# Moving tiles in SBUF so that the two operands of each matrix product start at chosen distances modulo 128 bytes

## The edit

Only places change; the instructions and their order are the same. By the sizes of the tiles and the rounding to 32 bytes, the starts modulo 128 are these (moving tile minus stationary tile, modulo 128):

| product | columns | matmuls | distance before | after |
|---|---|---|---|---|
| xT with W0 | 256 | 384 | 32 | 64 |
| nod with adj | 256 | 768 | 0 | 64 |
| fea with W1, W2 | 256 | 768 | 32 | 64 |
| alpha with h (s11) | 256 | 384 | 0, 32, 64, 96 by slot | 64 |
| adj with h, alpha with h (s2, s10) | 258 | 768 | 0, 32, 64, 96 by slot | 64 |
| fea with WA | 258 | 384 | 32 (hi), 64 (lo) | 64 |
| fea with WB | 512 | 384 | 96 | 0 |

The second half row of h and WA starts 258 floats behind the first, before and after, which adds 8 bytes to its distance. The tiles of statistics, two to six floats each, which had a tile per slot, become one tile with four adjacent parts.

```diff
+        def narrow(name, cols):
+            row = sb(name, [P, SLOTS * cols])
+            return [row[:, g * cols:(g + 1) * cols] for g in range(SLOTS)]
+
+        def mixed(tile):
+            return tile[:, 0:2 * ROW].rearrange("p (t f) -> p t f", t=2)[:, :, 0:FA]
+
+        ROW, H_COLS = FA, 544
         W0 = [sb(f"W0_{s}", [P, 2, F], FR) for s in ("hi", "lo")]
         W1 = [sb(f"W1_{s}", [P, 2, F], FR) for s in ("hi", "lo")]
         W2 = [sb(f"W2_{s}", [P, 2, F], FR) for s in ("hi", "lo")]
-        WA = [sb(f"WA_{s}", [P, 2, FA], FR) for s in ("hi", "lo")]
+        adj_hi, adj_lo = slots("adj_hi", C, FR), slots("adj_lo", C, FR)
+        alpha_hi, alpha_lo = slots("alpha_hi", C, FR), slots("alpha_lo", C, FR)
+        WA = [mixed(sb(f"WA_{s}", [P, H_COLS], FR)) for s in ("hi", "lo")]
+        xT_in = slots("xT_in", C)
...
+        P1 = slots("P1_", C)
+        half_line = sb("half_line", [P, 16])
+
+        xT_hi, xT_lo = slots("xT_hi", C, FR), slots("xT_lo", C, FR)
+        nod_hi, nod_lo = slots("nod_hi", C, FR), slots("nod_lo", C, FR)
+        fea_hi, fea_lo = slots("fea_hi", C, FR), slots("fea_lo", C, FR)
         WB = [sb(f"WB_{s}", [P, 2, 2 * F], FR) for s in ("hi", "lo")]
+        h_hi, h_lo = slots("h_hi", H_COLS, FR), slots("h_lo", H_COLS, FR)
+
+        P0 = slots("P0_", 2 * FA)
...
-        stats = [slots(f"stats{l}_", 6) for l in range(4)]
...
+        stats = [narrow(f"stats{l}_", 6) for l in range(4)]
...
-        def mixed(tile):
+        def wide(tile):
             return tile[:, :].rearrange("p (t f) -> p t f", t=2)
```

More of the change, by code:

```diff
@@ L60, in build @@
         W2 = [sb(f"W2_{s}", [P, 2, F], FR) for s in ("hi", "lo")]
-        WA = [sb(f"WA_{s}", [P, 2, FA], FR) for s in ("hi", "lo")]
+        adj_hi, adj_lo = slots("adj_hi", C, FR), slots("adj_lo", C, FR)
+        alpha_hi, alpha_lo = slots("alpha_hi", C, FR), slots("alpha_lo", C, FR)
+        WA = [mixed(sb(f"WA_{s}", [P, H_COLS], FR)) for s in ("hi", "lo")]
+        xT_in = slots("xT_in", C)
+        adj_in = slots("adj_in", C)
+        adj3_in = slots("adj3_in", C)
+        X0 = slots("X0_", C)
+        X1 = slots("X1_", C)
+        X2 = slots("X2_", C)
+        X3 = slots("X3_", C)
+        tmp = slots("tmp", C)
+        P1 = slots("P1_", C)
[3 more added lines that the diff above has]
+        fea_hi, fea_lo = slots("fea_hi", C, FR), slots("fea_lo", C, FR)
         WB = [sb(f"WB_{s}", [P, 2, 2 * F], FR) for s in ("hi", "lo")]
+        h_hi, h_lo = slots("h_hi", H_COLS, FR), slots("h_lo", H_COLS, FR)
+        P0 = slots("P0_", 2 * FA)
         b0_bc = sb("b0_bc", [P, F])
@@ L70, in build @@
         bv_sb = sb("bv_sb", [P, 2])
[L73 to L88, removed]
-        stats = [slots(f"stats{l}_", 6) for l in range(4)]
[L90 to L96, removed]
+        stats = [narrow(f"stats{l}_", 6) for l in range(4)]
+        nmean = [narrow(f"nmean{l}_", 2) for l in range(4)]
+        powin = [narrow(f"powin{l}_", 4) for l in range(4)]
+        rstd = [narrow(f"rstd{l}_", 4) for l in range(4)]
+        nmr = {l: narrow(f"nmr{l}_", 2) for l in (1, 2, 3)}
+        rinv = narrow("rinv", 2)
+        absum = narrow("absum", 2)
+        mask = narrow("mask", 2)
         X = [X0, X1, X2, X3]
@@ L374, in s9 @@
                     last = nc.tensor.transpose(ring[g][:, t * P:(t + 1) * P],
-                                               mixed(P0[g])[:, t, F + 1:FA].to_broadcast([P, P]), ident[:, :])
+                                               wide(P0[g])[:, t, F + 1:FA].to_broadcast([P, P]), ident[:, :])
                 last.then_inc(s9_done, 1)
@@ L633, in logits @@
                     last = nc.scalar.activation(tmp[g][:, t * N:(t + 1) * N], ring[g][:, 0:N], ACT.Identity,
-                                                bias=mixed(P0[g])[:, t, F:F + 1])
+                                                bias=wide(P0[g])[:, t, F:F + 1])
                 last.then_inc(s_ready, 1)
@@ L1268, in p0 @@
                 dve.wait_ge(s8a_done, count(g, k))
-                tt(mixed(P0[g]), pair[0][:, :, 0:FA], bk_bc[:, :].unsqueeze(1).to_broadcast([P, 2, FA]), ALU.add).then_inc(P0_ready, 1)
+                tt(wide(P0[g]), pair[0][:, :, 0:FA], bk_bc[:, :].unsqueeze(1).to_broadcast([P, 2, FA]), ALU.add).then_inc(P0_ready, 1)
             def leaky(g, k):
@@ L1293, in z3 @@
                     half = ring[g][:, t * F:(t + 1) * F]
-                    last = stt(half, half, rinv[g][:, t:t + 1], mixed(P0[g])[:, t, 0:F], ALU.mult, ALU.add)
+                    last = stt(half, half, rinv[g][:, t:t + 1], wide(P0[g])[:, t, 0:F], ALU.mult, ALU.add)
                 last.then_inc(z3_ready, 1)
```

## What the kernel has to compute

```python
def layer0(x, adj):  return (adj @ (x @ W + b)) / adj.sum(-1, keepdims=True)
def layer1(x, adj):  return relu((adj @ x) @ kernel1) * (x has a nonzero in the row)
def layer2(x, adj):
    Ah = adj + I; dh = rsqrt(Ah.sum(-1))
    return relu((dh[:, None] * Ah * dh[None, :]) @ x @ kernel2 + bias2)
def layer3(x, adj):
    Xw = x @ Wv + bv
    e = leaky_relu((Xw @ aw[:d])[None, :] + (Xw @ aw[d:])[:, None] + ab, 0.2)
    alpha = adj * exp(e);  T = alpha / (alpha.sum(-1, keepdims=True) + 1e-12)
    return relu(x @ Wk[0] + T @ x @ Wk[1] + T @ T @ x @ Wk[2] + bk.sum(0))
for layer in (layer0, layer1, layer2, layer3):
    x = layernorm(x + layer(x, adj))
```

## Where the time went without the edit

| what | value |
|---|---|
| median of three runs | 554.65 us |
| profiled execution | 554.8 us, span 552.9 us, mean granted clock 0.996 |
| PE busy (matmul) | 534.5 us (97%), 4064 instructions |
| PEld busy (weight load) | 510.8 us (92%) |
| DVE, POOL, ACT busy | 501.1 us (91%), 459.2 us (83%), 416.3 us (75%) |
| DMA | mean 81 GB/s, 24.9% of the engines' time on the main queue |

### Profiler output for the unedited kernel

The page is one execution under the profiler, slowest core; times in us unless marked ns, Lnnn a source line. Parts: engine busy times, 40 slices in busy tenths (PEclk is TensorE's granted clock), DMA queues, the critical chain, the costliest instruction groups (busy, mean ns, idle before and its releaser), DMA issues.

```text
span 552.9 us, 12273 instructions
## 1 busy us (share of the span) xinstructions
PE 534.5 (97%) x4064; PEld 510.8 (92%) x4064; DVE 501.1 (91%) x1223; ACT 416.3 (75%) x927; POOL 459.2 (83%) x574
## 2 busy tenths in 40 slices
PE   7899999999999999999999999999999999999984
PEld 6798999999999999999999999999999998999873
DVE  4998989989999889989899899998999988799887
ACT  5488788687976879677876978868797687965665
POOL 4899998989988899888989899897998889582454
PEclk9999999999999999999999999999999999999998
DMA  8854012340032301432105411224004210100003
GB/s 280 206 172 134 1 40 64 110 171 19 19 120 89 133 19 38 118 107 98 38 19 152 133 37 38 79 94 168 19 22 130 76 59 2 59 20 2 0 1 152
DMA packets 25222, 44.73 MB, mean 81 GB/s; under 512 B 3184, under 2 KB 3824, under 8 KB 25200
## 3 DMA queue, kind: packets, MB, share of 16 engines
q1 hardware_dynamic: 24912, 44.05, 24.9%
q10 hardware_dynamic: 288, 0.39, 0.4%
HBM read 36.05 MB, written 8.39 MB: 80 GB/s over the span
## 4 chain that ended last, share of the span: by engine, by line
PE 83%; DVE 12%; issue 2%; DMA 1%; POOL 1%; ACT 1%; SPq 0%; POOLq 0%; DVEq 0%
PE pair L281 37%; PE ring L271 12%; PE ring L273 12%; PE ring L272 12%; PE pair L273 2%; PE pair L271 2%; PE ring L350 2%; PE pair L272 2%; DVE stats L1212 2%; PE ring L374 1%; DVE ring L1294 1%; DMA xT_in<-xT_dram 1%; DVE nod_lo L1252 1%; DVE X L1300 1%; DVE X L1324 1%
## 5 line engine op out<-in xcount | busy, mean ns | idle before, releaser
L656 ACT ACTIVATE X<-X,nmr,rstd 128x256 f32<-128x256 f32 x190 | 102.4, 592 | 47.4 <-POOL nmr L953 47.1
L936 POOL TENSOR_TENSOR rstd<-powin,minus_half 128x2 f32<-128x2 f32 (+1 forms) x124 | 103.4, 837 | 34.8 <-DVE nmean L1220 34.8
L1212 DVE BATCH_NORM_STATS2 stats<-X 128x6 f32<-128x512 f32 x128 | 89.9, 707 | 1.2
L271 PE MATMUL ring<-adj_hi,nod_lo 128*128 128x256 f32 x256 | 73.2, 286 | 2.9 <-DVE nod_lo L1247 1.6
L573 ACT ACTIVATE fea_hi<-ring 128x512 fp32r<-128x512 f32 x96 | 56.8, 592 | 21.5 <-PE ring L273 15.6
L271 PE MATMUL ring<-W_hi,fea_lo 128*128 128x256 f32 x256 | 72.4, 283 | 0.1
L273 PE MATMUL ring<-adj_hi,nod_hi 128*128 128x256 f32 x256 | 72.3, 282 | 0.0
L272 PE MATMUL ring<-adj_lo,nod_hi 128*128 128x256 f32 x256 | 72.2, 282 | 0.0
L273 PE MATMUL ring<-W_hi,fea_hi 128*128 128x256 f32 x256 | 71.7, 280 | 0.0
L272 PE MATMUL ring<-W_lo,fea_hi 128*128 128x256 f32 x256 | 71.4, 279 | 0.0
L1204 DVE TENSOR_TENSOR fea_lo<-ring,fea_hi 128x512 fp32r<-128x512 f32 x96 | 63.8, 683 | 5.9 <-ACT fea_hi L573 5.7
(11 more groups left out here) (124 smaller groups left out, 1909.2 us busy)
## 6 DMA issues: line engine op xcount, KB each, us to landing
adj_in<-adjT_dram SPq DMA_DIRECT2D x64, 256.0 KB, 2.8
xT_in<-xT_dram SPq DMA_DIRECT2D x32, 256.0 KB, 3.3
X<-x_dram SPq DMA_DIRECT2D x32, 256.0 KB, 2.6
out_dram<-X SPq DMA_DIRECT2D x32, 256.0 KB, 2.0
P<-wk_dram SPq DMA_DIRECT2D x3, 256.0 KB, 4.1
P<-w_dram SPq DMA_DIRECT2D x2, 256.0 KB, 5.5
X<-bk_dram SPq DMA_DIRECT2D x3, 128.0 KB, 6.6
P<-w_dram ACTq DMA_DIRECT2D x1, 256.0 KB, 3.6
```

What stands on the lines that cost most here:

```text
L271: mm(o, lhs(1, t, i), rhs(0, t), start=t == 0, stop=False)
L656: half = nc.scalar.activation(nodes(target)[:, t, :], nodes(source)[:, t, :], ACT.Identity, scale=rstd[l][g][:, t:t + 1], bias=nmr[l][g][: ...
L936: tt(rstd[l][g][:, 0:n], powin[l][g][:, 0:n], minus_half[:, 0:n], ALU.pow).then_inc(rstd_ready[l], 1)
L1212: nc.vector.bn_stats(stats[l][g][:, :], by_turns(x3(g, last) if l == 3 else X[l][g])).then_inc(st_ready[l], 1)
```

## Expected

TensorE, with 83% of the chain, was taken as the bound; savings of 1.8, 0.8, 2.3 and perhaps 0.7 us made 5.6 us, lowered to a likeliest 3 us, so 551.6 us, range 546.0 to 555.3 us.

## On the chip

The edit hardly moved the run time (-0.15%).

The kernel takes 553.88 us after the change (median of 20 runs, 553.17 to 554.28) against 554.62 us before (20 runs): a ratio of 0.9985, with a 95% interval of 0.9980 to 0.9991. It is 0.74 us faster, a quarter of what was forecast and less than 0.2% of the time. The profiled execution took 553.32 us, with a span of 551.4 us at a granted clock of 0.996, as before.

What follows compares the result with a forecast made beforehand.

Steps and rivals of the forecast that it cites:

- nod with adj: TensorE, 256-column products: distance 64 instead of 0 saves 768 times 2.3 ns, 1.8 us.
- VectorE, at 91%, and GpSimd will take back part.: Other engines: VectorE and GpSimd absorb part of TensorE's 5.6 us saving; no size of its own, likeliest gain 3 us.
- the doubt about the pace: TensorE in s2: 119 ns at distance 64 against 120 at 0, so 64 likely gains one ns rather than two.
- The gain per matmul, 119.0 against 116.7 ns: TensorE, mid-span: 21 starts at distance 0 against 18 at 32; places seem to cost up to 2.3 ns per 256-column matmul.
- fea with W1 and W2 and xT with W0: TensorE, the other 256-column products: perhaps 0.7 us saved.
- The 512-column products: TensorE, 384 products going to distance 0: the unknown, left at zero.
- a loss of 1.9 us as the risk: Distance 0 costs 384 512-column matmuls 5 ns each, 64 gives nothing over 32: 556.5 us; chance of slower 0.12.
- The 1,152 products of 258 columns: TensorE: starts 119 to 121 ns apart against about 118 expected, 2.3 us saved.
- alpha with h, at 0.8 us: TensorE in s11, 256 columns: 384 times about 2 ns saved, 0.8 us.
- the sum of 5.6 us: TensorE's total saving if distance 64 gives every product the best pace seen: 1.8, 0.8, 2.3 and perhaps 0.7 us.

## Looking back

### Why the forecast of a 3 us gain was wrong

The forecast: TensorE bounds the kernel; 64 bytes between the operands' starts saves it up to 5.6 us; the other engines take back part; a gain of 3 us, to 551.6 us. The kernel took 553.88 us, 0.74 us less than before.

**The main cause.** The faster pace is real, but behind TensorE's own work stood a second chain, through VectorE, GpSimd and ScalarE, that holds a turn of the loop (four graphs) at almost exactly the same length. From start to start TensorE's matmuls take 7.8 us less in sum, and a turn stays at 65.4 us (65.44 before, 65.41 after). With part of VectorE's work left out, the kernel before keeps its turn at 65.45 us, and that of the kernel after falls to 64.63 us; the times are 552.34 and 546.76 us. So the change is worth 5.6 us where VectorE has room, and 0.74 us where it has none. What keeps the 5.6 us below 7.8 was not traced.

**The step that failed: "VectorE, at 91%, and GpSimd will take back part."** The forecast gave this part no size of its own: it and the doubt about the pace together lowered 5.6 to 3 us. The other engines took back nine tenths, 7 of 7.8 us. The chain that did it alternates: VectorE's statistics and low parts, GpSimd's powers (for the norms), normalisations and its multiplication of tmp (the exponentials) by adj, ScalarE's rounding, VectorE's low parts, and TensorE; by one tally of the trace TensorE holds only some 26 of the 65.4 us. Busy shares of 91% (VectorE) and 83% (GpSimd) did not show it, since each engine has room taken alone. A hint of how tight it was stood in the trace of before: the largest entry of VectorE's waits for TensorE came to 7.4 us in 330 us, 1.5 us in a turn, while TensorE's saving is about 1 us in a turn.

**Faster matmuls also moved the others.** GpSimd's normalisation went from 669 to 741 ns; it stayed at 752 ns when the statistics tiles were given their own starts again, so it is not their packing, and fell to 696 ns when the products were made slow again, so timing has a part in it. With part of GpSimd's work left out the kernel before even rose to 570.20 us, while VectorE's low part of alpha stretched from 818 to 1248 ns. What the second chain's length would be without these meetings was not measured.

**The sizes of the terms.** The gain per matmul, 119.0 against 116.7 ns, rested on two stretches; the means over the trace were 119.4 and 117.4, and after the change both kinds are near 115. So nod with adj gained 3.0 us (1.8 forecast), fea with W1 and W2 and xT with W0 3.1 us (0.7), as the best pace seen before was not the best that the change brought. The 512-column products, counted as zero with a loss of 1.9 us as the risk, gained 1.7 us (233.3 to 228.9 ns). The 1,152 products of 258 columns, counted at 2.3 us, and alpha with h, at 0.8 us, gained nothing (119.7 and 118.9 ns in both kernels). So that the sum of 5.6 us came out as near to 7.8 as it did is luck: 3.1 us of it came from kinds that gained nothing. The trace of before already told against these two terms: there the third slot of each four was at distance 64, and it started 119.0 to 120.1 ns apart, the other slots 118.3 to 120.9. These are the products whose moving tile has rows 258 floats apart, so that the second half starts 8 bytes off the chosen distance. But the first half, at 64 bytes, is hardly faster (118.5 against 119.3 ns for alpha with h after the change), and another row distance was not tried, so the reason stays open.

**What was right.** TensorE did bound the kernel before: with part of VectorE's work left out, its turn did not move. And the distance does change the pace: with the 256- and 258-column products put at distance 0, fea with its weights went to 119.1 ns from 114.9, nod with adj to 119.2 from 115.5, and the time to 554.68 us, against 553.73 us for the kernel at distance 64 with a statistics tile for each slot, measured beside it.

### What to carry to other kernels

When the busiest engine is made faster, price the gain by the next chain and not by the engine's own sum: leave out work of another engine in the kernel before and see whether the length of a turn moves at all, then do the same in the kernel after. In the kernel before, a turn that does not move says only that the other engine is not the limit yet; how close behind it is shows when the busiest engine is made faster. Count a matmul from its start to the next start, by kind and over the whole trace; durations and the chain of the page both hide waits of 0.1 to 0.3 us, such as a step that took 0.35 us from start to start after the change and 0.12 us before. Less work on one engine can make the whole slower: with part of GpSimd's work left out, the kernel before took 570.20 us.

### What was not expected of the hardware

The place of the two operands in SBUF changes a matmul's mean pace by 3 to 4%: for 256 columns 119 ns at distance 0, 117.4 to 117.8 at 32 and 114.7 to 115.5 at 64 bytes modulo 128; 512 columns took 233.3 ns at distance 96 and 228.9 at 0. Neither operand's own place does it. By the sizes of the tiles, counted from the first tile's start, nod and adj both lay at 96 modulo 128 before the change (119.4 ns) and both at 0 in the run that put all products of 256 and 258 columns at distance 0 (119.2 ns). The Trainium skill (SBUF — State Buffer, section "SBUF: two separate sides") says that on the engines' side only the ports shared by VectorE and GpSimd contend and that TensorE never waits there. The runs show that TensorE's pace is not free of where its own two operands lie, and the measurement decides; whether its two reads meet, and where, no run shows.

The distance does not fix the pace by itself. At 64 bytes a product ran at 113 to 114 or at about 118 ns, mostly for all of its twelve matmuls: the product of nod with adj in the first slot, from the same places in every turn, stayed near 118 ns at 133.8 and at 330.1 us, and went over to 113 to 114 ns after its first five matmuls at 199.2 and at 264.6 us. At distance 0 no product's median was under 117 ns. What picks one of the two paces stays open. And the products that move rows 258 floats apart gained nothing from 64 bytes.
